# Moving a routing table's scatters on GpSimd, and routing steps into a normalising chain on VectorE, in a graph layer with a mixture of experts

## Chip, cores, metric

One NeuronCore of one Trainium2 chip. The metric is the device time of one execution in microseconds (us), taken as the median of several runs. Engines: PE (TensorE), DVE (VectorE), ACT (ScalarE), POOL (GpSimd), SP (SyncE, which here only issues DMAs).

## What is computed

```python
# x: 2048 x 512, 32768 edges (src, dst, weight), sorted by dst
x = x + relu(segment_sum(edge_weight * (layernorm(x) @ W)[dst], src) + bias)     # graph layer
xf = layernorm(x)                                                               # 2048 x 512
scores = sigmoid(xf @ gate_w.T); top_scores, top_idx = top_k(scores, 2)         # 64 experts
top_scores = top_scores / (sum(top_scores) + 1e-20) * 2.5
# each (token, choice) pair takes the next place of its expert; places from 1024 up are dropped
y = (silu(x_e @ w1[e]) * (x_e @ w3[e])) @ w2[e]                                 # per expert, H = 256
x = x + silu(xf @ sw1) * (xf @ sw3) @ sw2 + sum_k(top_scores_k * y_k)           # shared and routed
```

All data are float32.

## The kernel before

The program is one hand-written instruction stream per engine; semaphores order them. Products of full accuracy use operands split in a high and a low part (`mm3`, L285: three matmuls).

**Sorting, 0 to 230 us.** Edges are sorted by source, partly by 112 indirect scatters on POOL (L438), while PE forms `hw = layernorm(x) @ W` and stores it to DRAM.

**Blocks, 230 to 640 us.** 16 blocks of 128 nodes. POOL gathers 256 tiles of 128 edge rows from DRAM into a ring of 24 (L459). For each block every engine runs `aggregate(b)`, a loop over groups of four edge tiles ("quads", mostly 5 in a block), and then `boundary(b)`. In the loop DVE makes, twice for a quad, `row_oh` (L1146), the low part of the weighted rows `gw_lo` (L1148) and `row_w` (L1152); PE multiplies (L671, L672, L675). In `boundary(b)` PE computes the router's logits of block b-1, the shared expert's first products of b-1 and its second of b-3, and turns the normalised rows of block b (L654). DVE adds the aggregate to the rows (L1179, `x1_done`), normalises them by the chain bn_stats, bn_aggr and twelve instructions on one column (L1183 to L951, each link waiting for the one before through the semaphore of a `Steps` object), writes `xn` (L1192), and then does two routing steps: `place(b-2)`, which turns the counts of earlier pairs into each pair's rank in its expert and makes `lanes`, and `choose(b-1)`, which takes the two best experts. PE's `record` waits for `lanes_ready`, its `precede` for `choice_ready`. Blocks 0 to 3 are unrolled, 4 to 15 are a loop with register addresses.

**Transition, 640 to 690 us.** `boundary(16)` to `boundary(19)` finish the pipeline. DVE makes the table of the first 128 pairs of each expert (`rows_tab`, semaphore `tables`), and `spare_tiles` (L1217) lays out tiles for pairs of rank 128 and more ("far" pairs).

**Experts, 660 to 1060 us.** 64 tiles, one for each expert (with these inputs no expert needs a spare tile). For tile t POOL gathers its token rows (`x_gather`, L471, four buffers, waiting for `ext_ready`), PE turns them (L687), multiplies with the expert's weights, DVE and ACT split weights and activations, ACT copies the result out (L886, `ey_evac`), and POOL scatters it (`y_scatter`, L475). POOL's order is written out: the gather of tile t, the scatter of tile t-4, and in two of three tiles one `far_scatter` (L466), which writes 128 records of two words to `far_dram`; 32 of them, up to tile 47. Records of pairs with a rank below 128 get an index past the bound there and aren't written. The last four tiles (60 to 63) read their table from `far_dram`: SP waits for `far_done`, reads four small pieces (L389, the place of each by one register load, L388) and only then issues those tiles' weights; POOL waits for `far_in` (L510).

**Tail.** The scattered results are read back and added.

Of the kernel before, what the change touches and what calls it, by code (L numbers as in the profile page):

```python
# [4 lines left out]
fp32 = mybir.dt.float32  # L5
f32r = mybir.dt.float32r
bf16 = mybir.dt.bfloat16
i32 = mybir.dt.int32
# [5 lines left out]
P = 128  # L14
# [39 lines left out]
FAR = 1 << 16  # L54
FIXED_STEPS = EXPERTS // DEEP - 2
FAR_TILES = TOPK * TILES * 3 // 2
# [24 lines left out]
def build_program(nc, x, src, dst, edge_weight, gnn_w, gnn_bias, gate_w, w1, w3, w2, sw1, sw3, sw2, out):  # L81
    ctx = ExitStack()
    with ctx:
# [11 lines left out]
        far_dram = nc.dram_tensor("far_dram", [EXPERTS * CAP, TOPK], u32).ap()  # L95
# [121 lines left out]
        def split_views(t):  # L217
# [47 lines left out]
        far_filled, far_known, far_made, far_done, far_in = (  # L265
            sem("far_filled"), sem("far_known"), sem("far_made"), sem("far_done"), sem("far_in"))
# [54 lines left out]
        def _(sp):  # L321
# [64 lines left out]
            with sp.Fori(FIXED_STEPS, middle) as g:  # L386
                for c in range(2 * DEEP, 3 * DEEP):
                    where = sp.value_load(tile_row[0:1, 1, bass.ds(DEEP * g + c, 1)], min_val=0, max_val=EXPERTS * CAP // P - 1)  # L388
                    sp.dma_start(rows_tab[:, bass.ds(DEEP * g + c, 1), :],  # L389
                                 far_dram.rearrange("(l p) j -> p l j", p=P)[:, bass.ds(where, 1), :]).then_inc(far_in, 16)  # L390
# [15 lines left out]
        def _(pool):  # L406
# [54 lines left out]

            pool.wait_ge(xn2_stored, 16 * TILES)
            pool.wait_ge(tables, 1)

            def far_scatter(n):
                pool.indirect_dma_start(far_dram, bass.IndirectOffsetOnAxis(far_i[:, n // TOPK, n % TOPK:n % TOPK + 1], 0),  # L466
                                        far_rec[:, n // TOPK, n % TOPK], None,
                                        bounds_check=EXPERTS * CAP - 1, oob_is_err=False).then_inc(far_done, 16)
# [19 lines left out]
            for t in range(PLAIN_TILES):  # L488
                pool.wait_ge(ext_ready, t + 1)
                x_gather(t % DEEP, rows_tab[:, t, 0:1])  # L490
                if t >= Y_LAG:
                    pool.wait_ge(ey_evac, t - Y_LAG + 3)
                    y_scatter(t % 2, rows_tab[:, t - Y_LAG, 1:2])
                if t == 0:
                    pool.wait_ge(tables, 2)
                    pool.iota(far_rec[:, :, 0, 0].bitcast(i32), [[P, TILES]], base=0, channel_multiplier=1)
                    pool.iota(far_rec[:, :, 1, 0].bitcast(i32), [[P, TILES]], base=0, channel_multiplier=1)
                    pool.iota(far_rec[:, :, 0, 1].bitcast(i32), [[2 * P, TILES]], base=0, channel_multiplier=2)
                    pool.iota(far_rec[:, :, 1, 1].bitcast(i32), [[2 * P, TILES]], base=1, channel_multiplier=2
                              ).then_inc(far_made, 1)  # L500
                if t == 1:
# [864 lines left out]
```

## Time and profile before

| | |
|---|---|
| median of 3 runs | 1109.06 us (1106.16 to 1109.17) |
| profiled execution | 1103.78 us, its span 1101.6 us |
| busy, share of the span | PE 83%, DVE 76%, ACT 49%, POOL 59% |
| DMA | 225.01 MB, mean 204 GB/s |
| chain that ended last | PE 28%, DVE 18%, POOL 17%, issue 14%, DMA 13% |

The span runs from the first to the last instruction of the program; the execution's own time is 2.2 us longer. The median lies 5.3 us above the profiled execution. Busy shares are means over stages with different limits, and a matmul's end is modelled, so that a busy PE may be a waiting one. Idle time in brackets stands ahead of an instruction, with what ended it.

### The profile page before, as it was taken

Reading aid. Unit: us, or ns where it says so; the run is one execution under the profiler, and the core shown is the slowest. Engines: PE = TensorE matmul, PEld = TensorE weight load, DVE = VectorE, ACT = ScalarE, POOL = GpSimd, SP = SyncE. Lnnn points to the kernel's source line nnn. Section 1 sums busy time; section 2 is a strip of 40 time slices with the busy share of each in tenths; the row PEclk is TensorE's granted clock in tenths of the full one; section 3 lists DMA queues with packets and bytes.
Section 4 is the critical chain, followed back from the end, with each engine's and each line's share of the span. In section 5 each row is a group of like instructions: output and inputs, shape, how many; then the busy total and the mean of one; then the engine's idle time right before and its main releaser. Section 6 shows DMA issues by size and latency. Waiting matters only on the chain.

```text
span 1101.6 us, 17957 instructions
## 1 busy us (share of the span) xinstructions
PE 912.8 (83%) x3675; PEld 634.9 (58%) x3676; DVE 838.2 (76%) x1802; ACT 539.1 (49%) x936; POOL 654.2 (59%) x566
## 2 busy tenths in 40 slices
PE   2099998369999999999999986889888988899850
PEld 0056655136566666666666665667676766676640
DVE  7988889257777777777777746787877787778657
ACT  0078878123333333333333214677767777677640
POOL 1377777677756756666666002677777676656630
PEclk9999999689999999999999988999999999999985
DMA  9254011377755655555555254788878888888729
GB/s 343 77 136 154 30 40 30 97 209 211 212 159 166 197 149 174 170 169 170 169 171 170 83 208 153 276 294 309 317 280 300 297 315 302 293 305 283 270 92 390
DMA packets 86045, 225.01 MB, mean 204 GB/s; under 512 B 19743, under 2 KB 29855, under 8 KB 85506
## 3 DMA queue, kind: packets, MB, share of 16 engines
q1 hardware_dynamic: 45042, 131.62, 33.4%
q0 software_dynamic: 35328, 84.20, 25.9%
q10 hardware_dynamic: 5648, 8.92, 2.3%
q14 instruction: 20, 0.16, 0.1%
q8 instruction: 7, 0.11, 0.1%
HBM read 202.38 MB, written 39.06 MB: 219 GB/s over the span
## 4 chain that ended last, share of the span: by engine, by line
PE 28%; DVE 18%; POOL 17%; issue 14%; DMA 13%; ACT 4%; DVEq 4%; ACTq 0%; POOLq 0%; SPq 0%
POOL sort_dram L438 11%; DMA rows<-xn_dram,rec 11%; PE psum L675 9%; PE psum L287 4%; PE psum L288 3%; PE psum L289 3%; PE psum L671 3%; PE psum L672 3%; ACT sw_hi L856 3%; POOL far_dram L466 2%; PE psum L687 2%; POOL ys_dram L475 1%; POOL rows L459 1%; DVE gw_lo L1148 1%; ACT scratch L886 1%
## 5 line engine op out<-in xcount | busy, mean ns | idle before, releaser
L459 POOL DMA_INDIRECT rows<-hw_dram,scan x256 | 258.5, 1010 | 143.7 <-issue 75.8
L823 ACT ACTIVATE gw_hi<-rows,scan x158 | 110.8, 720 | 280.0 <-PE psum L672 251.1
L287 PE MATMUL psum<-sw_hi,xt_hi 128*128 128x512 f32 x448 | 188.6, 421 | 4.1 <-DVE acc L1173 3.7
L288 PE MATMUL psum<-sw_hi,xt_lo 128*128 128x512 f32 x448 | 181.0, 404 | 0.0
L289 PE MATMUL psum<-sw_lo,xt_hi 128*128 128x512 f32 x448 | 180.8, 404 | 0.0
L438 POOL DMA_INDIRECT sort_dram<-rec,rows x112 | 125.4, 1119 | 69.2 <-DVEq L1000 35.3
L675 PE MATMUL psum<-rows,row_w 128*128 x316 | 165.9, 607 | 0.0
L475 POOL DMA_INDIRECT ys_dram<-scratch,rec x56 | 92.9, 1658 | 86.5 <-ACT scratch L886 72.1
L1270 DVE TENSOR_TENSOR sw_lo<-rows,sw_hi 128x2048 fp32r<-128x2048 f32 x48 | 110.0, 2292 | 43.1 <-ACT sw_hi L856 43.1
L1148 DVE SCALAR_TENSOR_TENSOR gw_lo<-rows,scan,gw_hi x158 | 118.2, 748 | 32.3 <-issue 16.6
L471 POOL DMA_INDIRECT rows<-xn_dram,rec x60 | 91.8, 1530 | 63.8 <-issue 63.6
L671 PE MATMUL psum<-gw_hi,row_oh 128*128 x158 | 105.2, 666 | 22.0 <-DVE gw_lo L1148 22.0
L287 PEld LDWEIGHTS psum<-sw_hi,xt_hi 128*128 128x128 f32 x448 | 87.5, 195 | 21.8 <-DVE xt_lo L1169 4.1
L289 PEld LDWEIGHTS psum<-sw_lo,xt_hi 128*128 128x128 f32 x448 | 86.8, 194 | 21.3
L288 PEld LDWEIGHTS psum<-sw_hi,xt_lo 128*128 128x128 f32 x448 | 87.0, 194 | 17.5
L856 ACT CAST sw_hi<-rows 128x2048 fp32r<-128x2048 f32 x48 | 91.1, 1898 | 0.0
L671 PEld LDWEIGHTS psum<-gw_hi,row_oh 128*128 128x128 f32 x158 | 30.4, 192 | 87.1 <-issue 87.1
L687 PE MATMUL psum<-ident,rows 128*128 128x128 f32 x256 | 46.4, 305 | 37.8 <-DMA rows<-xn_dram,rec 33.3
L1146 DVE TENSOR_SCALAR row_oh<-onehot,scan 128x128 fp32r (+1 forms) x158 | 46.8, 296 | 36.3 <-issue 33.7
L879 ACT ACTIVATE hid<-psum 128x256 f32<-128x256 f32 x64 | 24.7, 385 | 92.7 <-PE psum L289 92.7
L675 PEld LDWEIGHTS psum<-rows,row_w 128*128 128x128 f32 x316 | 60.1, 194 | 15.8
L466 POOL DMA_INDIRECT far_dram<-rec x32 | 52.0, 1624 | 28.0 <-issue 28.0
(245 smaller groups left out, 1866.2 us busy)
## 6 DMA issues: line engine op xcount, KB each, us to landing
rows<-in_L_ffn_w_dram SPq DMA_DIRECT2D x144, 512.0 KB, 5.4
scan<-in_L_ffn_w_dram SPq DMA_DIRECT2D x48, 512.0 KB, 5.7
ys_dram<-zeros SPq DMA_DIRECT2D x4, 2048.0 KB, 8.4
rows<-ys_dram SPq DMA_DIRECT2D x12, 512.0 KB, 7.7
acc<-in_x_dram SPq DMA_DIRECT2D x1, 4096.0 KB, 13.7
hw_dram<-scratch ACTq DMA_DIRECT2D x16, 256.0 KB, 3.2
rows<-hw_dram,scan POOLq DMA_INDIRECT x256, 3.7
xn_dram<-scratch ACTq DMA_DIRECT2D x16, 256.0 KB
```

The lines of the kernel that those rows point to most:

```text
L287: pe.matmul(o, a_hi, b_hi, start=first, stop=False)
L288: pe.matmul(o, a_lo, b_hi, start=False, stop=False)
L289: return pe.matmul(o, a_hi, b_lo, start=False, stop=last)
L438: pool.indirect_dma_start(sort_dram, bass.IndirectOffsetOnAxis(slot_index[:, c:c + 1], 0), scatter_rec[:, c], None).then_inc(scatter_done[ ...
L459: pool.indirect_dma_start(ring[:, PAIR * j + r], None, hw_dram, bass.IndirectOffsetOnAxis(sdst[:, t:t + 1], 0)).then_inc(gathered[j], 16)
L475: pool.indirect_dma_start(ys_dram, bass.IndirectOffsetOnAxis(index, 0), xn[:, s], None, bounds_check=YROWS - 1, oob_is_err=False).then_inc ...
L671: pe.matmul(psum[:, 0], row_oh[:, s], g_hi[:, slot, :], start=False, stop=True, skip_group_check=True)
L675: pe.matmul(psum[:, 0], row_w[:, s], ring[:, bass.ds((q % QUADS_RING) * QUAD + (2 * s + 1), 1), :], start=False, stop=True, skip_group_che ...
L823: nc.scalar.activation(g_hi[:, bass.ds(((q + b) % 2) * 2 + s, 1), :], ring[:, bass.ds((q % QUADS_RING) * QUAD + 2 * s, 1), :], ACT.Copy, s ...
L856: nc.scalar.copy(w13_hi[s], w_raw[d][:, 0:KD * 2 * H]).then_inc(w13h, 1)
L1148: v.scalar_tensor_tensor(g_lo[:, slot, :], ring[:, bass.ds((q % QUADS_RING) * QUAD + 2 * s, 1), :], sew[:, split], g_hi[:, slot, :].bitcas ...
L1270: v.tensor_tensor(w13_lo[s], w_raw[c % DEEP][:, 0:KD * 2 * H], w13_hi[s].bitcast(fp32), ALU.subtract).then_inc(w13l, 1)
```

## The change

1. **Far records.** `far_dram` is laid out by rank first and expert second, so that a pair's index is rank x 64 + expert; every pair of rank below 1024 is now written, not the far ones alone. The index is made in `place` (`place_first`, one more instruction for a block), the five instructions that made it in `spare_tiles` go. On POOL the 32 scatters stand behind the last gather of edge rows and ahead of the first `x_gather`, each pair of them waiting for the `lanes_ready` of its block. SP reads a piece by two register loads (part and expert).
2. **Routing steps.** The steps of `place(b-2)` and `choose(b-1)` stand between the links of the chain of block b (`norm_and_route`), ahead of `xn`. `boundary(16)` keeps the old order.
3. **Transition on DVE.** `spare_tiles` stands behind `split13(0, 0)`, `split13(0, 1)` ahead of `boundary(19)`.

```diff
-                    where = sp.value_load(tile_row[0:1, 1, bass.ds(DEEP * g + c, 1)], min_val=0, max_val=EXPERTS * CAP // P - 1)
+                    part = sp.value_load(tile_row[0:1, 1, bass.ds(DEEP * g + c, 1)], min_val=0, max_val=FAR_PARTS - 1)
+                    e = sp.value_load(tile_row[0:1, 0, bass.ds(DEEP * g + c, 1)], min_val=0, max_val=EXPERTS - 1)
...
+            pool.wait_ge(far_filled, 16)
+            pool.wait_ge(far_made, 1)
+            for b in range(TILES):
+                pool.wait_ge(lanes_ready, b + 1)
+                for k in range(TOPK):
+                    pool.indirect_dma_start(far_dram, bass.IndirectOffsetOnAxis(far_i[:, b, k:k + 1], 0), far_rec[:, b, k], None,
+                                            bounds_check=EXPERTS * CAP - 1, oob_is_err=False).then_inc(far_done, 16)
+
             pool.wait_ge(xn2_stored, 16 * TILES)
             pool.wait_ge(tables, 1)
...
             for t in range(PLAIN_TILES):
                 pool.wait_ge(ext_ready, t + 1)
                 x_gather(t % DEEP, rows_tab[:, t, 0:1])
+                if t == Y_LAG:
+                    pool.wait_ge(tables, 2)
                 if t >= Y_LAG:
                     pool.wait_ge(ey_evac, t - Y_LAG + 3)
                     y_scatter(t % 2, rows_tab[:, t - Y_LAG, 1:2])
-                if t == 0:
...
-                if t == 1:
-                    pool.wait_ge(far_filled, 16)
-                    pool.wait_ge(far_known, 1)
-                    pool.wait_ge(far_made, 1)
-                if t < FAR_TILES and t % 3:
-                    far_scatter(t - 1 - t // 3)
...
+            def place_first(b):
+                sp_.wait()
+                v.scalar_tensor_tensor(far_i[:, bass.ds(b, 1), :].rearrange("p a k -> p (a k)"),
+                                       rank_of(b), float(EXPERTS), own_of(b), ALU.mult, ALU.add)
...
+            def norm_and_route(b):
...
+                if ranked:
+                    place_product(b - 2)
+                v.wait_ge(x1_done, b + 1)
+                hold(v)
+                sk.add(v.bn_stats(stats[:, 0], row(b)))
+                if ranked:
+                    place_rank(b - 2)
+                sk.wait()
+                hold(v)
+                sk.add(v.bn_aggr(mv[:, 0], stats[:, 0]))
+                if ranked:
+                    place_first(b - 2)
...
+                sk.add(v.tensor_scalar(guess.bitcast(i32), a0.bitcast(i32), 1, None, ALU.logical_shift_right))
+                if chosen:
+                    choose_best(b - 1)
+                sk.wait()
...
+            boundary(TILES + 1)
             split13(0, 0)
+            spare_tiles()
             boundary(TILES + 2)
             x_low(0, 0)
+            split13(0, 1)
             boundary(TILES + 3)
-            split13(0, 1)
-            spare_tiles()
             step(0, 0)
```

How the instructions stand, at three places. **DVE, boundary of block 3** (the last unrolled one; the loop has the same order with register instructions between). `stats`, `mv`, `newton`, `rstd` belong to the chain, `rec` and `route_r` to the routing. Before:

```order
L1179 SCALAR_TENSOR_TENSOR acc<-psum,acc 128x512 [waits agg_ready]
L1183 BN_STATS stats<-acc 128x6 [waits x1_done]
L1186 BN_AGGR mv<-stats 128x2 [waits dve_block]
L939 TENSOR_SCALAR mv<-mv 128x1 [waits dve_block]
...
L951 TENSOR_SCALAR rstd<-rstd 128x1 [waits dve_block]
L1192 TENSOR_SCALAR scratch<-acc,mv,rstd 128x512 [waits t2_ready,xn2_stored,dve_block]
L1122 TENSOR_TENSOR scratch<-route_r,psum 128x128 [waits before_ready]
L1124 TENSOR_REDUCE rec<-scratch 128x2 [waits dve_place]
...
L1112 TENSOR_TENSOR route_r<-rec,iota_f 128x128 [waits recorded,dve_choose]
L1114 TENSOR_TENSOR scratch<-route_r 128x64 [waits dve_choose]
```

Now:

```order
L1269 SCALAR_TENSOR_TENSOR acc<-psum,acc 128x512 [waits agg_ready]
L1141 TENSOR_TENSOR scratch<-route_r,psum 128x128 [waits before_ready]
L1179 BN_STATS stats<-acc 128x6 [waits x1_done]
L1146 TENSOR_REDUCE rec<-scratch 128x2 [waits dve_place]
L1184 BN_AGGR mv<-stats 128x2 [waits dve_block]
L1154 SCALAR_TENSOR_TENSOR rec<-rec 128x2 [waits dve_place]
...
L1121 TENSOR_TENSOR route_r<-rec,iota_f 128x128 [waits recorded,dve_choose]
L1214 SCALAR_TENSOR_TENSOR newton<-rstd,newton 128x1 [waits dve_block]
L1216 SCALAR_TENSOR_TENSOR rstd<-newton,rstd 128x1 [waits dve_block]
L1127 TENSOR_TENSOR scratch<-route_r 128x64 [waits dve_choose]
L1220 TENSOR_SCALAR rstd<-rstd 128x1 [waits dve_block]
L1274 TENSOR_SCALAR scratch<-acc,mv,rstd 128x512 [waits t2_ready,xn2_stored,dve_block]
```

The ten routing instructions stood behind `xn` and now stand ahead of it, with one more (L1154).

**POOL, from the last edge gathers to the first tiles.** Before:

```order
L459 DMA rows<-hw_dram,scan 128x512 x3
L471 DMA rows<-xn_dram,rec 128x512 [waits ext_ready,tables,xn2_stored]
...
L471 DMA rows<-xn_dram,rec 128x512 [waits ext_ready]
L466 DMA far_dram<-rec 65536x2 [waits far_made,far_known,far_filled]
L471 DMA rows<-xn_dram,rec 128x512 [waits ext_ready]
L466 DMA far_dram<-rec 65536x2
L471 DMA rows<-xn_dram,rec 128x512 [waits ext_ready] x2
L475 DMA ys_dram<-scratch,rec 4096x512 [waits ey_evac]
```

Now:

```order
L459 DMA rows<-hw_dram,scan 128x512 x3
...
L472 DMA far_dram<-rec 73728x2 [waits lanes_ready,far_made,far_filled]
L472 DMA far_dram<-rec 73728x2
L472 DMA far_dram<-rec 73728x2 [waits lanes_ready]
...
L479 DMA rows<-xn_dram,rec 128x512 [waits ext_ready,tables,xn2_stored]
L479 DMA rows<-xn_dram,rec 128x512 [waits ext_ready] x4
L483 DMA ys_dram<-scratch,rec 4096x512 [waits ey_evac,tables]
```

No scatter of far records stands between the tiles any more, and all 32 stand ahead of the first tile's gather.

**DVE, transition.** `sw_lo` 128x2048 is `split13`, `hid` 128x256 is `gated` of tile 0, which PE's next transposition waits for. Before, from `boundary(18)` on:

```order
L1282 TENSOR_TENSOR xt_lo<-psum,xt_hi 128x512 [waits exh_ready]
L1173 TENSOR_TENSOR acc<-acc,psum 128x512 [waits y_ready]
L1270 TENSOR_TENSOR sw_lo<-scan,sw_hi 128x2048 [waits w13h]
L1221 SCALAR_TENSOR_TENSOR rec<-rec 128x32
...
L1247 TENSOR_TENSOR texp_f<-texp_f,scratch 128x1 [waits dve_tiles]
L1282 TENSOR_TENSOR xt_lo<-psum,xt_hi 128x512 [waits exh_ready]
L1276 TENSOR_TENSOR sw_lo<-rows,sw_hi 128x1024 [waits w2h]
L1294 TENSOR_TENSOR hid<-hid,psum 128x256 [waits sil_ready]
```

Now:

```order
L1354 TENSOR_TENSOR xt_lo<-psum,xt_hi 128x512 [waits exh_ready]
L1342 TENSOR_TENSOR sw_lo<-scan,sw_hi 128x2048 [waits w13h]
L1263 TENSOR_TENSOR acc<-acc,psum 128x512 [waits y_ready]
L1354 TENSOR_TENSOR xt_lo<-psum,xt_hi 128x512 [waits exh_ready]
L1348 TENSOR_TENSOR sw_lo<-rows,sw_hi 128x1024 [waits w2h]
L1366 TENSOR_TENSOR hid<-hid,psum 128x256 [waits sil_ready]
```

The layout of the spare tiles left this stretch (it stands ahead of `boundary(18)` now) and one addition (L1263) moved behind `split13`.

## Rows read from the trace of the kernel before

**Rows 1.** Windows: us, busy of each engine, PE clock, DMA share, GB/s.

```profile
450.00:500.00 50.00, 48.34 (x193) 31.58 (x192) 39.46 (x115) 17.10 (x26) 30.30 (x31) 1.00 0.57 166
...
985.00:1010.00 25.00, 23.33 (x110) 18.56 (x110) 20.69 (x21) 19.37 (x28) 13.99 (x9) 1.00 0.92 320
```

**Rows 2.** Timeline from block 8's boundary to block 9's, DVE and PE: start, us, instruction, idle before.

```profile
442.94 0.69 DVE L1179 SCALAR_TENSOR_TENSOR acc<-psum,acc 128x512 f32 x1
...
447.37 0.61 DVE L1192 TENSOR_SCALAR scratch<-acc,mv,rstd 128x512 f32 x1 [0.21 <-DVE rstd L951]
...
451.17 0.23 DVE L1114 TENSOR_TENSOR scratch<-route_r  x1 [0.19 <-DVE route_r L1112]
...
453.06 0.65 PE L654 MATMUL psum<-ident,scratch 128*128 128x128 f32 x4
...
453.64 0.28 DVE L1146 TENSOR_SCALAR row_oh<-onehot,scan 128x128 fp32r x1 [2.25 <-issue]
...
455.18 0.49 PE L671 MATMUL psum<-gw_hi,row_oh 128*128 x1 [0.82 <-DVE gw_lo L1148]
...
469.40 0.69 DVE L1179 SCALAR_TENSOR_TENSOR acc<-psum,acc 128x512 f32 x1
```

**Rows 3.** Waits from 250 to 640 us: engine, line, releaser: total, times, longest.

```profile
POOL rows L459 <- SPq L355: 63.3, 12, 8.1
...
PE psum L671 <- DVE gw_lo L1148: 11.6, 13, 1.1
```

**Rows 4.** Timeline of the transition, DVE and PE.

```profile
661.74 0.69 DVE L1169 TENSOR_TENSOR xt_lo<-psum,xt_hi 128x512 fp32r<-128x512 f32 x1 [3.10 <-ACT xt_hi L843]
...
671.35 0.18 DVE L1221 SCALAR_TENSOR_TENSOR rec<-rec 128x32 f32<-128x32 f32 x1
...
674.90 0.69 DVE L1282 TENSOR_TENSOR xt_lo<-psum,xt_hi 128x512 fp32r<-128x512 f32 x1
...
676.64 0.41 DVE L1294 TENSOR_TENSOR hid<-hid,psum 128x256 f32<-128x256 f32 x1
...
677.11 0.49 PE L705 MATMUL psum<-ident,hid 128*128 128x128 f32 x1 [7.61 <-DVE hid L1294]
```

**Rows 5.** Chain that ended last, among the experts: start, us, what.

```profile
729.76 0.61 ACT scratch L886
...
733.12 1.74 POOL far_dram L466
...
735.16 7.02 DMA rows<-xn_dram,rec
...
748.25 0.50 ACT scratch L886
```

**Rows 6.** Timeline of PE: transposition of tiles 0, 5, 48, 59.

```profile
660.92 0.28 PE L687 MATMUL psum<-ident,rows 128*128 128x128 f32 x1
...
696.77 0.39 PE L687 MATMUL psum<-ident,rows 128*128 128x128 f32 x1 [1.02 <-DMA rows<-xn_dram,rec]
...
961.28 0.39 PE L687 MATMUL psum<-ident,rows 128*128 128x128 f32 x1 [0.73 <-DMA rows<-xn_dram,rec]
...
1023.93 0.28 PE L687 MATMUL psum<-ident,rows 128*128 128x128 f32 x1
```

**Rows 7.** Timeline of POOL: last edge gather and first token gather.

```profile
605.56 0.96 POOL L459 DMA_INDIRECT rows<-hw_dram,scan  x1 [0.30 <-issue]
652.33 1.03 POOL L471 DMA_INDIRECT rows<-xn_dram,rec  x1 [45.81 <-issue]
```

**Rows 8.** The far scatters by tile: durations ns min/median/max, first and last start.

```profile
L466 POOL DMA_INDIRECT far_dram<-rec x32: 981/1732/2016, 673.5 to 953.7; - x32
```

**Rows 9.** Timeline of SP and POOL at the last four tiles.

```profile
1014.45 4.77 SPq L389 DMA_DIRECT2D rec<-far_dram  x4
...
1021.95 1.22 POOL L513 COPY stage<-rec 128x1 uint32 x1
```

**Rows 10.** SP's far reads, line L389: time from issue to landing.

```profile
DMA to landing us min/median/max: 2.0/2.8/3.2
```

More of the change, by code:

```diff
@@ L1125, in place @@
+            def place_first(b):
+                sp_.wait()
+                v.scalar_tensor_tensor(far_i[:, bass.ds(b, 1), :].rearrange("p a k -> p (a k)"),
+                                       rank_of(b), float(EXPERTS), own_of(b), ALU.mult, ALU.add)
                 if not (isinstance(b, int) and b < 1):
                     v.wait_ge(recorded, b)
[L1127 to L1130 removed]
@@ L1131, in place, with place_second @@
-                last.then_inc(lanes_ready, 1)
-                assert sp_.n == PLACE_STEPS
+                place_lanes(b, 0)
+            def place_second(b):
+                place_lanes(b, 1).then_inc(lanes_ready, 1)
+                assert sp_.n == PLACE_STEPS
+            def place(b):
+                place_product(b)
+                place_rank(b)
+                place_first(b)
+                place_second(b)
+            def norm_and_route(b):
+                ranked, chosen = within(b, 2), within(b, 1)
+                guess, o = newton[:, 3, 0:1], rstd[:, 0:1]
+                a0, a1, a2 = mv[:, 0, 1:2], newton[:, 1, 0:1], newton[:, 2, 0:1]
+                sk.base, sk.n = b * NORM_STEPS, 0
+                if ranked:
[11 more added lines that the diff above has]
+                sk.wait()
+                sk.add(v.tensor_scalar(a0, a0, EPS, None, ALU.add))
+                if ranked:
+                    place_second(b - 2)
+                sk.wait()
+                sk.add(v.tensor_scalar(a1, a0, 0.25, None, ALU.mult))
+                sk.add(v.tensor_scalar(a2, a0, 0.0625, None, ALU.mult))
+                sk.add(v.tensor_scalar(guess.bitcast(i32), a0.bitcast(i32), 1, None, ALU.logical_shift_right))
+                if chosen:
+                    choose_best(b - 1)
+                sk.wait()
+                sk.add(v.tensor_scalar(o.bitcast(i32), guess.bitcast(i32), -1.0, float(RSQRT_GUESS), ALU.mult, ALU.add))
+                sk.wait()
+                sk.add(v.scalar_tensor_tensor(guess, o, a0, o, ALU.mult, ALU.mult))
+                if chosen:
+                    choose_index(b - 1)
+                sk.wait()
+                sk.add(v.scalar_tensor_tensor(o, guess, -3.0, o, ALU.add, ALU.mult))
+                sk.wait()
+                sk.add(v.scalar_tensor_tensor(guess, o, a1, o, ALU.mult, ALU.mult))
+                if chosen:
+                    choose_own(b - 1)
+                sk.wait()
+                sk.add(v.scalar_tensor_tensor(o, guess, -3.0, o, ALU.add, ALU.mult))
+                if chosen:
+                    choose_pair(b - 1)
+                sk.wait()
+                sk.add(v.scalar_tensor_tensor(guess, o, a2, o, ALU.mult, ALU.mult))
+                sk.wait()
+                sk.add(v.scalar_tensor_tensor(o, guess, -3.0, o, ALU.add, ALU.mult))
+                if chosen:
+                    choose_both(b - 1)
+                sk.wait()
+                sk.add(v.tensor_scalar(o, o, -0.125, None, ALU.mult))
+                sk.wait()
+                assert sk.n == NORM_STEPS, sk.n
@@ L1214, in _ @@
             v.sem_inc(tables, 1)
-            boundary(TILES + 1)
             def spare_tiles():
```

98 lines of the change are left out of this document (46 added, 52 removed).

## Prediction

> **What bounds the kernel now.** I read the page's 40 slices first, then the chain that ended last, then timelines of the stages where the change acts.
>
> In the blocks (230 to 640 us) the windows show PE busy 48.3 of 50 us and DVE 39.5 [rows 1], so PE looks like the bound. The timeline says otherwise. After block 8's aggregate DVE adds it at 442.94, ends the chain and writes `xn` at 447.37, goes on with routing until 451.40, and starts the next block's `row_oh` at 453.64; PE, which had turned `xn` at 453.06, sits idle 0.82 us until DVE's `gw_lo` lets L671 start at 455.18 [rows 2]. The next addition follows 14.2 us after that, at 469.40, a block of 26.46 us [rows 2]. So DVE is late at the start of an aggregate: 13 such waits, 11.6 us in all [rows 3]. `xn` itself is early: written at 447.98, used at 453.06, 5.1 us of cover [rows 2].
>
> In the transition PE stands still 7.61 us until `gated` of tile 0 starts on DVE at 676.64; ahead of it DVE did `spare_tiles`, 671.35 to 674.90 [rows 4].
>
> Among the experts the chain of work goes round through ACT's copy of a result, POOL's scatter, a far scatter (1.74 us), the token gather (7.02 us to landing), PE, and ACT again: 729.76 to 748.25, 18.49 us for three tiles [rows 5]. PE waits for the gather at tile 5 and at tile 48 [rows 6]. From tile 5 to 48 there are 43 steps in 264.51 us, 6.15 each; from 48 to 59, where POOL issues no far scatter any more, 11 steps in 62.65 us, 5.70 each [rows 6]. The last far scatter starts at 953.7 [rows 8]; all else is the same in both parts. So the kernel has its own measurement of experts without far scatters.
>
> **The change part by part.**
>
> *Experts.* Two of three tiles lose a far scatter, 1.74 us with 0.30 us of issue ahead of it (the gap that POOL's instructions show, [rows 7]), 2.04 us off a loop of 18.49 us that spans three tiles. The loop alone would give (18.49 - 2.04) / 3 = 5.48 us a tile. The other end is no gain, 6.15, should something else hold the step. I take 5.70, the row of this same work: 54 steps from tile 5 to 59 take 327.16 us now [rows 6] and 54 x 5.70 = 307.8 then: **-19.4 us** (0 to -31).
>
> *Block boundaries.* Routing behind `xn` takes 447.98 to 451.40, 3.4 us [rows 2]. Moved between links that wait for each other, its steps fill idle engine time, while one instruction (`place_first`, as small as the one-column links) comes on top. What is saved lies between nothing (each step only lengthens the chain) and 3.4 us; the trace of before has no interleaved chain. The chain from the addition to `xn` takes 4.43 us [rows 2] for 14 instructions between, most of one column, so much of it is waiting, and I estimate that half to two thirds of the 3.4 is saved. Only the first 0.8 to 0.9 us can count: then PE is the later one, with its shared expert. So PE's 13 waits go and no more, with the 14.2 us from L671 to the next addition left as they are: **-11.6 us** [rows 3] (0 to -13). `xn` comes later, by at most the 3.4 us that now stand ahead of it, under 5.1 us of cover: nothing. New waits in the chain are for `before_ready` and `recorded`, ended a block earlier, and `logits_ready`, whose matmuls PE does first after the aggregate: nothing. A shorter block asks for gathers sooner; POOL waits 63.3 us for free buffers in this stage [rows 3], so it can.
>
> *POOL's 32 scatters.* They go behind the last edge gather (605.56, done 606.52) and ahead of the first token gather (652.33), 45.8 us idle [rows 7]; both ends come some 11 us earlier, the idle time stays. An edge gather issues every 0.96 + 0.30 = 1.26 us [rows 7], 32 of them 40 us: they fit. The last pair waits for block 15's `lanes_ready`, which comes before `tables`, for which the token gather waits anyway. Two rows disagree on the price of a scatter: 0.98 us at the least and 1.73 us at the median, among the experts [rows 8]. At 1.73 + 0.30 the 32 take 65 us, 19 too many. I take the lower price, since the edge gathers, issued while DVE works on blocks, are nearest in place: **0** (up to +15).
>
> The Trainium skill (SBUF — State Buffer, Who interferes with whom) says that a DVE instruction in a two-port mode and a GpSimd one shut each other out for a whole instruction, so that a DMA issued on GpSimd waits for its descriptors. By that rule the scatters would be slow wherever DVE is busy, and the sum would have the +15. In this trace edge gathers keep 0.96 us while DVE is busy, so I give it a chance below and no place in the sum.
>
> *Transition.* `spare_tiles`, 3.55 us [rows 4], moves ahead of `boundary(18)`, where DVE is idle 3.10 us [rows 4] and the layout is five instructions shorter. One addition of 128x512 (0.69 us, as L1179 in [rows 2], 0.6 to the next start) comes into its old place. `gated` comes 3.55 - 0.6 = 2.95 us earlier and PE with it, being idle only for that: **-3.0 us** (0 to -3.6). The gathers of tiles 2 and 3 no longer stand behind the first far scatter (673.5, [rows 8]).
>
> *SP's far reads.* Four reads go out in 4.77 us, 1.47 us apart [rows 9], about 1.1 of it for the register load and its arithmetic. A second load for each adds 4 x 1.1 = 4.4 us. The last read lands at some 1018.9 + 2.0 [rows 9, 10] = 1020.9; POOL takes up the late tiles at 1021.95, behind the wait for `far_in`. So POOL would wait until about 1025.3, and its gathers of tiles 60 to 63 follow one another on POOL: **+3.1 us** (0 to +4.4). The weights of tile 60, behind these reads on SP, come later too, but the wait for the token rows is longer. The fill of `far_dram` grows from 512 to 576 KB, on ACT's queue near 210 us, with nothing waiting: nothing.
>
> Sum: -19.4 - 11.6 - 3.0 + 3.1 = -30.9 us. The profiled execution would take 1103.78 - 30.9 = 1072.9. The median lies 5.3 us above the profiled one: 1109.06 - 30.9 = **1078.2 us**. Its own range, with POOL's scatters hidden: 1070 to 1086.
>
> **Rivals.**
>
> *A. The interleaved chain is no shorter* (the routing steps' own waits line up behind the chain's, two semaphores in turn). For it: PE busy 97% in the blocks, register instructions between all of them. Against: two independent chains. No gain in the blocks: 1078.2 + 11.6 = 1090.
>
> *B. The experts are held elsewhere.* With more work per time the DMA engines, 0.92 busy and 320 GB/s in the fast stretch [rows 1], lengthen the gathers, or ACT and DVE's splitting sets the step. A step of 5.9 instead of 5.70 costs 54 x 0.2 = 11: 1089. Other way round, the loop of 5.48 holds: 54 x 0.22 = 12 less, 1066.
>
> *C. POOL's scatters are late* (2.03 us each, as among the experts and by the page's rule). 65 - 46 = 19 us too long; the first token gather has some 4 us to spare (issued 652.33, used 660.92 [rows 6, 7], landing between): +15, 1093.
>
> *D. Slower than before,* the same place: all 30.9 us are lost if the first gather comes 35 us late, that is if 32 scatters need 46 + 35 = 81 us, 2.5 us each or more. The dearest one seen is 2.02 + 0.30 [rows 8]. DMA with 4096 writes of 8 bytes instead of almost none could hold the token gathers behind them in POOL's queue and do the same. Against: it needs more than any row. Some 1115.
>
> *E. The change doesn't do what it says:* if waits of the moved steps eat all that is gained, the time stays at 1109.
>
> **How the numbers follow.** Forecast 0.60; A 0.12; B slow 0.10, B fast 0.06; C 0.07; D 0.03; E 0.02. The predicted time is the forecast's. Below 1066 and above 1092 lie C, D, E and little else, some 0.15: range 1066 to 1092. A measurement of this kernel can tell 0.3%, 3.3 us, from no change. Faster: all but D and E, 0.95; same 0.02; slower 0.03.
>
> **What would show it.** Blocks: PE's waits for L1148's successor gone, the distance of two additions in the loop 25.6 us instead of 26.5, DVE now waiting for PE (`split_used`) at a block's start. POOL: 32 scatters at 1.3 us each, done before the first token gather. Transition: PE's wait of 7.61 near 4.7. Experts: 5.7 us a tile throughout. Late tiles: POOL waiting 3 us for `far_in`. Wrong it would be if scatters on POOL ran past `tables`, or if the step among the experts stayed at 6.1 with PE waiting for something other than token rows.

## The result, and the profile after

The changed kernel takes 1058.86 us, median of 4 runs (1057.60 to 1061.64), beside 1108.05 for the kernel before (1106.16 to 1109.17): ratio 0.9561, 95% interval 0.9534 to 0.9588. That is 49.2 us less, where 30.9 were forecast, and 1058.86 lies below the range of 1066 to 1092. Two further comparisons gave 1060.66 beside 1107.10 and 1060.46 beside 1108.50.

The profiled execution took 1061.64 us, so between the two profiled executions there are 42.1 us (1103.78 to 1061.64). The page of the changed kernel: span, PE's busy time, the chain that ended last by engine, and the group of PE's additions into an aggregate (before, that group had 22.0 us of idle time ahead of it).

```profile
span 1059.8 us, 17986 instructions
...
PE 907.1 (86%) x3675; PEld 630.3 (59%) x3676; DVE 826.8 (78%) x1813; ACT 538.7 (51%) x936; POOL 639.6 (60%) x566
...
PE 48%; POOL 15%; DMA 11%; DVE 11%; issue 9%; ACT 5%; POOLq 0%; DVEq 0%; ACTq 0%; SPq 0%
...
L668 PE MATMUL psum<-gw_hi,row_oh 128*128 x158 | 104.9, 664 | 10.0 <-DVE gw_lo L1238 10.0
```

That group waits 12.0 us less for `gw_lo`, about the 11.6 of the 13 waits of [rows 3]; between 250 and 640 us none is left.

The boundary of block 8 in DVE's timeline and PE's (start, us, instruction, idle before), against [rows 2]:

```profile
434.75 0.69 DVE L1269 SCALAR_TENSOR_TENSOR acc<-psum,acc 128x512 f32 x1
435.36 0.28 DVE L1141 TENSOR_TENSOR scratch<-route_r,psum 128x128 f32<-128x128 f32 x1
...
440.23 0.23 DVE L1127 TENSOR_TENSOR scratch<-route_r  x1
...
440.72 0.55 DVE L1274 TENSOR_SCALAR scratch<-acc,mv,rstd 128x512 f32 x1 [0.20 <-DVE rstd L1220]
443.19 0.29 DVE L1236 TENSOR_SCALAR row_oh<-onehot,scan 128x128 fp32r x1 [1.93 <-issue]
...
460.30 0.69 DVE L1269 SCALAR_TENSOR_TENSOR acc<-psum,acc 128x512 f32 x1
```

```profile
444.86 0.65 PE L651 MATMUL psum<-ident,scratch 128*128 128x128 f32 x4
445.66 0.50 PE L663 MATMUL psum<-bias_hi,one_r 1*128 1x512 f32 x1
446.09 0.50 PE L668 MATMUL psum<-gw_hi,row_oh 128*128 x1
```

`xn` starts 5.97 us after the addition instead of 4.43, but the next `row_oh` 8.44 us after it instead of 10.70: the interleaving saves 2.26 us of DVE's time. PE starts its aggregate with no wait, and the block is 25.55 us instead of 26.46. The waits turned round, as forecast: now DVE waits for PE to give a slot back (a wait on `split_used`).

```profile
DVE row_oh L1236 <- PE psum L669: 16.4, 15, 2.8
```

POOL's far scatters, by line (durations in ns, min/median/max, first and last start in us), and POOL's timeline where they end:

```profile
L472 POOL DMA_INDIRECT far_dram<-rec x32: 981/982/1061, 594.3 to 636.6; - x32
```

```profile
635.32 0.98 POOL L472 DMA_INDIRECT far_dram<-rec  x1 [2.46 <-DVE route_r L1149]
636.61 0.99 POOL L472 DMA_INDIRECT far_dram<-rec  x1 [0.30 <-issue]
637.94 1.05 POOL L479 DMA_INDIRECT rows<-xn_dram,rec  x1 [0.35 <-issue]
```

All 32 keep the low price, and the last pair waits for the last block's lanes. The first token gather comes 24.28 us after block 15's addition (613.66); before it was 652.33 - 628.17 = 24.16. Tile 0's transposition (below) comes 646.47 - 613.66 = 32.81 us after it, before 32.75, so the 4096 writes hold no gather back either. They cost nothing.

Tiles 0, 5, 48 and 59 on PE's timeline, against [rows 6]:

```profile
646.47 0.65 PE L684 MATMUL psum<-ident,rows 128*128 128x128 f32 x4
...
678.09 0.64 PE L684 MATMUL psum<-ident,rows 128*128 128x128 f32 x4
...
917.53 0.65 PE L684 MATMUL psum<-ident,rows 128*128 128x128 f32 x4
...
978.03 0.75 PE L684 MATMUL psum<-ident,rows 128*128 128x128 f32 x4
```

From tile 5 to 59 it is 299.94 us instead of 327.16, 5.55 a tile and not 5.70. PE's waits for token rows over just these steps (total, times, longest), before and then after:

```profile
PE psum L687 <- DMA rows<-xn_dram,rec: 32.3, 27, 3.1
```

```profile
PE psum L684 <- DMA rows<-xn_dram,rec: 6.1, 9, 1.1
```

The wait for token rows fell by 32.3 - 6.1 = 26.2 us, of the 27.2 that the stage lost.

Where the 41.8 us of span went, stage by stage (additions of blocks 0 and 15, transpositions of tiles 5 and 59 as marks):

| stage | before | after | measured | forecast |
|---|---|---|---|---|
| start to block 0's addition | 237.72 | 239.35 | +1.6 | 0 |
| block 0 to block 15 | 390.45 | 374.31 | -16.1 | -11.6 |
| block 15 to tile 5 | 68.60 | 64.43 | -4.2 | -3.0 |
| tile 5 to tile 59 | 327.16 | 299.94 | -27.2 | -19.4 |
| tile 59 to the end | 77.67 | 81.77 | +4.1 | +3.1 |

The first and the last row lie within what these stretches differ by from trace to trace: over all traces here the start takes 237.7 to 240.3 us, though no edit of the experiments touches it, and tile 59 to the end takes 77.7 to 81.7 us in the nine traces whose late tiles are those of the changed kernel, its own 81.7 being the longest.

Of the 15 steps from block to block, thirteen are 0.9 to 1.1 us shorter, as forecast, and one is unchanged. The other, from block 2 to block 3, took 23.84 us before and 19.95 now. Windows of that block (us, busy PE, PEld, DVE, ACT, POOL, then PE's clock, DMA share, GB/s), before and then after:

```profile
296.00:299.00 3.00, 1.23 (x4) 0.78 (x5) 1.99 (x5) 0.00 (x0) 2.29 (x2) 0.94 0.71 220
299.00:302.00 3.00, 3.00 (x6) 1.67 (x5) 1.96 (x6) 0.72 (x1) 2.21 (x3) 0.50 0.60 175
```

```profile
295.00:299.00 4.00, 4.00 (x16) 2.46 (x16) 3.46 (x9) 1.45 (x2) 3.09 (x4) 1.00 0.69 202
299.00:302.00 3.00, 3.00 (x11) 1.64 (x9) 2.66 (x8) 2.19 (x4) 2.39 (x3) 1.00 0.69 194
```

Before, PE stood there twice, 1.05 us ahead of its bias (at 296.73) and 1.04 ahead of L671 (at 298.27), and then ran at half clock (0.50, the 1.2 GHz level): 6 matmuls in 3 us instead of 11. Without the waits the clock stays at 1.00.

### The profile page after: what moved, and what is told of

Same layout as the page of the kernel before. It is cut to its first block, busy times and chain, and to the rows that moved or that the text cites. A ratio compares the mean times of both kernels' runs of the same rounds, so it can differ in the third digit from the quotient of the medians.

```text
span 1059.8 us, 17986 instructions
## 1 busy us (share of the span) xinstructions
PE 907.1 (86%) x3675; PEld 630.3 (59%) x3676; DVE 826.8 (78%) x1813; ACT 538.7 (51%) x936; POOL 639.6 (60%) x566
## 4 chain that ended last, share of the span: by engine, by line
PE 48%; POOL 15%; DMA 11%; DVE 11%; issue 9%; ACT 5%; POOLq 0%; DVEq 0%; ACTq 0%; SPq 0%
PE psum L672 12%; POOL sort_dram L438 11%; PE psum L285 8%; DMA rows<-xn_dram,rec 8%; PE psum L287 7%; PE psum L286 7%; ACT sw_hi L853 4%; PE psum L668 4%; PE psum L669 3%; DVE sw_lo L1342 2%; POOL ys_dram L483 2%; PE psum L684 2%; POOL rows L459 1%; DMA rows<-xn_dram,stage 1%; DVE scan L969 1%
## 5 line engine op out<-in xcount | busy, mean ns | idle before, releaser
L483 POOL DMA_INDIRECT ys_dram<-scratch,rec x56 | 83.0, 1482 | 131.3 <-ACT scratch L883 106.8
L1238 DVE SCALAR_TENSOR_TENSOR gw_lo<-rows,scan,gw_hi x158 | 118.4, 750 | 33.1 <-issue 17.9
L479 POOL DMA_INDIRECT rows<-xn_dram,rec x60 | 103.0, 1717 | 23.1 <-issue 18.1
L669 PE MATMUL psum<-gw_lo,row_oh 128*128 x158 | 63.7, 403 | 0.0
L575 PE MATMUL psum<-rows,hid 128*128 128x512 f32 x128 | 59.5, 609 | 0.0
```

The costliest lines, as they stand in the source:

```text
L483: pool.indirect_dma_start(ys_dram, bass.IndirectOffsetOnAxis(index, 0), xn[:, s], None, bounds_check=YROWS - 1, oob_is_err=False).then_inc ...
L1238: v.scalar_tensor_tensor(g_lo[:, slot, :], ring[:, bass.ds((q % QUADS_RING) * QUAD + 2 * s, 1), :], sew[:, split], g_hi[:, slot, :].bitcas ...
```

## Experiments

Theory, from these rows: (1) the interleaving is worth what PE waited at the boundaries and what the clock lost behind the waits; (2) the far scatters alone delayed the token rows; (3) the late tiles lose time to SP's far reads or to POOL. The changed kernel is the base of every edit. Tile marks are those of the table.

**The chain and the routing apart.** The nine `if ranked:` and `if chosen:` calls leave `norm_and_route`.

```diff
                     v.tensor_scalar(xn[:, 0], row(b), mv[:, 0, 0:1], rstd[:, 0:1], ALU.subtract, ALU.mult
                                     ).then_inc(xn2_ready, 1)
+                    if within(b, 2):
+                        place(b - 2)
+                    if within(b, 1):
+                        choose(b - 1)
```

> The routing steps stand behind xn again, all else as in the changed kernel. Theory: the blocks give 14.5 us of the gain (addition of block 15 at 613.66 instead of 628.17), of which 11 to 12 are PE's own waits at L668 and the rest what follows a wait (block 2 of the kernel before: clock 0.50 from 299 to 302 right behind two waits of 1.05 us). So the block is 26.4 us again instead of 25.56, the addition of block 15 comes at 626 to 629, PE waits 11 to 15 us for gw_lo, block 2 takes 23 to 24 us instead of 19.95 with a low clock behind its wait, the experts stay at 5.55 a tile, and the time is 1058.9 + 13 to 15 = 1072 to 1074. Rival: the blocks' gain beyond 11.6 came from the start and the scatters, not the chain: 1070. Second rival: part of the experts' gain comes from the blocks (DVE's phase): 1077 or more, with 5.6 to 5.7 a tile.

Measured: 1076.89 us (1072.55 to 1080.62) beside 1109.33, ratio 0.9702 (0.9642 to 0.9761). Two additions of the loop, PE's waits in the blocks, and the window behind the waits of block 2:

```profile
446.13 0.69 DVE L1250 SCALAR_TENSOR_TENSOR acc<-psum,acc 128x512 f32 x1
...
472.88 0.69 DVE L1250 SCALAR_TENSOR_TENSOR acc<-psum,acc 128x512 f32 x1
```

```profile
PE psum L668 <- DVE gw_lo L1219: 15.2, 14, 1.2
```

```profile
301.00:304.00 3.00, 3.00 (x6) 1.76 (x6) 2.15 (x5) 0.72 (x1) 2.13 (x3) 0.50 0.63 187
```

The block is 26.75 us, 1.2 more than interleaved and 0.3 more than in the kernel before; its routing holds one instruction more (`place_first`), so this is not quite the kernel before. Block 2 takes 23.88 us and the half clock is back. Block 15's addition comes at 633.43, 19.8 us later than in the changed kernel and later than I expected; from there to tile 5 it is 64.48 us, and tiles 5 to 59 take 300.97. So the interleaving is worth some 16 to 18 us by the medians (against the changed kernel's 1060.66, 1060.46 and 1058.86), more than 11.6, and it gives nothing to the experts: the second rival is out.

**All far scatters among the experts again.**

```diff
-                for k in range(TOPK):
-                    pool.indirect_dma_start(far_dram, bass.IndirectOffsetOnAxis(far_i[:, b, k:k + 1], 0), far_rec[:, b, k], None,
...
+                if t % 3 and t - 1 - t // 3 < TOPK * TILES:
+                    far_scatter(t - 1 - t // 3)
```

> All 32 far scatters stand among the experts again, two to every three tiles, all else as in the changed kernel. Theory: they alone account for the experts' gain: steps from tile 5 to 59 take 325 to 330 us instead of 299.9 (6.06 a tile), PE waits some 30 us for token rows instead of 6, the granted clock falls to about 0.98 there, the gathers of tiles 2 and 3 are late by some us; the time is 1058.9 + 27 to 30 = 1086 to 1089. Rival: the scatters cost only the 19.4 us that I forecast (54 x 0.36), and the other 8 came from gathers that start earlier: 1078 to 1080.

Measured: 1093.96 us (1090.86 to 1101.14) beside 1109.33, ratio 0.9878 (0.9809 to 0.9948). Tiles 5 to 59 take 330.53 us. PE's waits over them, and the window (PE's clock is the third number from the end):

```profile
PE psum L691 <- DMA rows<-xn_dram,rec: 34.1, 29, 2.7
```

```profile
682.00:1012.00 330.00, 290.23 (x1294) 227.48 (x1294) 255.92 (x270) 236.91 (x323) 222.80 (x137) 0.97 0.82 292
```

The experts' gain is undone entirely, through the wait for token rows, 34.1 instead of 6.1 us: 30.6 us for 32 scatters, 0.96 each. (Here each writes its 128 records, where the kernel before wrote almost none; its stage took 327.16.) The time is above what I expected by some 5 us. Of the 33.1 us between the profiled executions, 30.6 lie here, 1.8 ahead of block 15 and 2.0 from there to tile 5, and 1.2 come back behind tile 59. By the medians the scatters are worth 33 to 35 us, which with the interleaving's 16 to 18 is about the whole gain of 49.2.

**Half of them.** 16 early, 16 beside tiles 1 to 24; then, in a second kernel, the 16 beside tiles 25 to 47 (`16 <= t - 1 - t // 3` as the condition).

```diff
+                    if TOPK * b + k < 16:
+                        far_scatter(TOPK * b + k)
...
+                if t % 3 and t - 1 - t // 3 < TOPK * TILES - 16:
+                    far_scatter(16 + t - 1 - t // 3)
```

> 16 far scatters early, 16 among the experts, beside tiles 1 to 24. It tells why 5.70 a tile (tiles 48 to 59 of the kernel before) was too much. Theory, a wake: behind the last scatter the queue of late scatters and gathers takes some tiles to clear, so tiles 26 to 36 go at 5.6 to 5.75 and tiles 37 to 59 at 5.55; tiles 5 to 24 at 6.0 to 6.1. Rival 1, chance: 11 steps spread by some 0.1 a tile, so tiles 26 to 36 and 37 to 59 both lie at 5.5 to 5.6 from the first step. Rival 2, a different steady pace: 5.70 as far as tile 59, since something set at the start (gathers that are early) holds the 5.55. Time by theory and rival 1: 1058.9 + 13 to 15 = 1072 to 1074; by rival 2: 1078.

> 16 far scatters early, the other 16 among the experts beside tiles 25 to 47, so that the last one stands where it stood in the kernel before. Tiles 5 to 24 at 5.55, tiles 26 to 47 at 6.1 to 6.3. It asks again for the 5.70 a tile of tiles 48 to 59. By chance (11 steps spread by 0.1): 5.5 to 5.6 there. By a rhythm of three tiles that the scatters leave behind and that lasts: 5.65 to 5.75, though behind tile 24 in the run with the first half it was 5.52 at once. Time by either: within 3 us of the run with the first half, 1074 to 1080.

Measured: 1076.96 us (1075.92 to 1078.62) beside 1109.33, ratio 0.9720 (0.9666 to 0.9775), and 1074.65 us (1071.10 to 1076.97) beside 1107.10, ratio 0.9716 (0.9672 to 0.9760). Pace by stretch, us a tile, from PE's transpositions:

| kernel | tiles 5 to 24 | 26 to 37 | 37 to 48 | 48 to 59 |
|---|---|---|---|---|
| before | 6.25 | 6.03 | 6.20 | 5.70 |
| changed | 5.57 | 5.51 | 5.63 | 5.50 |
| all among | 6.15 | 6.23 | 6.39 | 5.66 |
| first half among | 6.19 | 5.52 | 5.90 | 5.56 |
| second half among | 5.53 | 6.07 | 6.15 | 5.56 |

Behind the last scatter the pace is 5.52 and 5.56, so 5.70 is not the pace without scatters. It need not be plain chance either. In the kernel before, PE's waits in tiles 49 to 59 fall on tiles 49, 51, 52 and 55 (1.26, 0.23, 0.60 and 1.26 us), and with all scatters among the experts on the same four (0.84, 0.27, 0.82 and 1.01); the last of them, before and then there:

```profile
1002.18 0.75 PE L687 MATMUL psum<-ident,rows 128*128 128x128 f32 x4 [1.26 <-DMA rows<-xn_dram,rec]
```

```profile
990.58 0.75 PE L691 MATMUL psum<-ident,rows 128*128 128x128 f32 x4 [1.01 <-DMA rows<-xn_dram,rec]
```

That is 3.3 and 2.9 us. With the second half alone it is tiles 49 and 55 (1.06 and 0.45), and in the seven traces that have neither scatters behind tile 24 nor another order of the late tiles it is 0 to 1.2 us. So some delay seems to last for eight tiles behind 32 scatters and to fade; no run with a longer stretch behind them shows it apart from chance. Single late gathers weigh as much in such a stretch: in the first-half kernel tiles 37 to 48 go at 5.90 because one step takes 8.03 us, 2.77 of it a wait for token rows, and the next 6.56. That kernel is slower than I expected by that much.

**SP's far reads behind the weights of tiles 60 to 63.** They fetch rows for tiles from 64 on, which these inputs don't need, and not for tiles 60 to 63 as the description of the kernel before says; POOL's wait for `far_in` stands ahead of tiles 60 to 63 all the same. One increment of `far_in` ahead lets POOL's first group go without them.

```diff
+            sp.sem_inc(far_in, 16 * DEEP)
...
             with sp.Fori(FIXED_STEPS, middle) as g:
-                for c in range(2 * DEEP, 3 * DEEP):
...
                 for c in range(DEEP, 2 * DEEP):
...
+                for c in range(2 * DEEP, 3 * DEEP):
...
```

> SP's four far reads stand behind the weight loads of tiles 60 to 63 instead of ahead of them (they fetch rows for tiles 64 on; POOL waits for each group of reads one group of tiles later). In the changed kernel the weights of tile 60 are issued at 976.6, 10.3 us behind the last ones of tile 59, while the DMA engines are 0.17 busy, and tile 60 takes 9.91 us. Theory: these 10 us on SP are the late tiles' loss. Weights of tile 60 then go out some 8 us earlier, tile 60 takes 5.5 to 6.5 us, the time is 1058.9 - 4 to 7 = 1052 to 1055. Rival: POOL is what is late there (the result scatter of tile 54 at 971.5 after 4.3 us idle, copies of indices between gathers): tile 60 stays above 8 us and the time falls by under 2.

Measured: 1059.33 us (1058.30 to 1062.50) beside 1109.33, ratio 0.9553 (0.9500 to 0.9607). SP's timeline at that place, in the changed kernel and then here:

```profile
966.33 0.33 SPq L370 DMA_DIRECT2D rows<-in_L_ffn_w_dram  x1
969.49 6.21 SPq L388 DMA_DIRECT2D rec<-far_dram  x4
976.61 0.82 SPq L365 DMA_DIRECT2D rows<-in_L_ffn_w_dram  x2
```

```profile
969.91 0.33 SPq L370 DMA_DIRECT2D rows<-in_L_ffn_w_dram  x1
972.12 0.81 SPq L365 DMA_DIRECT2D rows<-in_L_ffn_w_dram  x2
```

The weights of tile 60 follow 2.2 instead of 10.3 us behind those of tile 59, and the step to tile 60 takes 6.52 us instead of 9.91. But the step to tile 59 takes 7.78 instead of 5.12, with PE waiting 2.60 us for its rows, and the time is that of the changed kernel. The theory fell: moving SP's reads gave the late tiles nothing.

**POOL's index copies merged**, on top of the edit before: both indices of a late tile are copied together ahead of its gather, and the last four scatters' in one go.

```diff
+                    pool.tensor_copy(stage[:, DEEP + s:DEEP + s + 1],
+                                     rows_tab[:, bass.ds(DEEP * i + (PLAIN_TILES - Y_LAG + s), 1), 1]).then_inc(xstaged, 1)
                     pool.wait_ge(xstaged, DEEP * i + (s + 1))
...
-                    y_scatter_late(i, s)
+                    pool.wait_ge(ey_evac, DEEP * i + (PLAIN_TILES - Y_LAG + 3 + s))
+                    y_scatter(s % 2, stage[:, DEEP + s:DEEP + s + 1])
```

> On top of the far reads behind the weights: POOL copies both indices of a late tile together, one handshake in place of two, and the last four result scatters have their indices copied in one go. In the changed kernel POOL's part for tiles 60 to 63 has eight copies of 0.2 to 2.2 us with 0.9 us behind each, and the gathers of tiles 60 and 63 are the ones PE waits for (3.99 and 2.30 us). Theory: POOL is what is late in the last four tiles (moving the reads alone gave nothing). Each late tile loses 1.1 to 3 us on POOL and each of the last scatters 1.1: from tile 59 to the end 4 to 8 us less, the time 1051 to 1055. Rival: the gathers are late by the DMA queue (8.8 us to landing for tile 60), not by POOL: only the last scatter's 1.1 us is gained, 1057 to 1059.

> The kernel with far reads behind the weights and merged index copies, again, to see whether its 3 us hold with more runs. Theory: POOL's copies cost the late tiles 6 us (64.7 instead of 71.3 us from tile 59 to the end), so 3 to 6 us less than the changed kernel. Rival: chance, within 1.5 us.

Measured: 1057.46 us (1056.43 to 1058.48), ratio 0.9557 (0.9514 to 0.9599), beside the changed kernel's 1060.66 and 0.9572 (0.9526 to 0.9617); with more runs 1055.20 (1054.53 to 1059.10), ratio 0.9529 (0.9500 to 0.9558), beside 1060.46 and 0.9556 (0.9525 to 0.9586). Tiles 60 to 63 on PE, in the changed kernel and in the second run of this one:

```profile
987.94 1.13 PE L684 MATMUL psum<-ident,rows 128*128 128x128 f32 x4 [3.99 <-DMA rows<-xn_dram,stage]
994.43 0.75 PE L684 MATMUL psum<-ident,rows 128*128 128x128 f32 x4
1000.12 0.74 PE L684 MATMUL psum<-ident,rows 128*128 128x128 f32 x4
1007.77 1.06 PE L684 MATMUL psum<-ident,rows 128*128 128x128 f32 x4 [2.30 <-DMA rows<-xn_dram,stage]
```

```profile
985.75 0.64 PE L685 MATMUL psum<-ident,rows 128*128 128x128 f32 x4
991.62 0.65 PE L685 MATMUL psum<-ident,rows 128*128 128x128 f32 x4
996.84 0.75 PE L685 MATMUL psum<-ident,rows 128*128 128x128 f32 x4
1002.75 0.75 PE L685 MATMUL psum<-ident,rows 128*128 128x128 f32 x4 [0.19 <-DMA rows<-xn_dram,stage]
```

From tile 59 to 63 it is 22.0 us (1002.75 - 980.74) instead of 29.7; 2.2 of these 7.7 us were lost just ahead, where the step to tile 59 takes 7.33 us instead of 5.12, as with the reads moved alone. POOL's copies, with 0.9 us of handshake each, cost the late tiles some 3 to 5 us (merged copies with the reads still ahead of the weights were not tried). They stand in the kernel before too, with the same 0.9 us, so they are a further gain and not what the change had added. Both comparisons give 3 to 5 us less than the changed kernel, though the intervals of the ratios overlap. By the medians it is the fastest kernel here.

**The table of spare tiles**, back behind the split of tile 1, and in a third place, DVE's gap of 5.51 us.

```diff
             split13(0, 0)
-            spare_tiles()
             boundary(TILES + 2)
             x_low(0, 0)
-            split13(0, 1)
             boundary(TILES + 3)
+            split13(0, 1)
+            spare_tiles()
```

> The changed kernel once more, beside the other three on the same chip, as their measure. 1057 to 1062; block 15 added at 613 to 615, 5.5 to 5.6 us a tile from tile 5 to 59, some 74 us from tile 59 to the last instruction of the busy engines.

> DVE's table of spare tiles stands behind the split of tile 1 again, ahead of the first expert step; all else as in the changed kernel. Theory: gated of tile 0 comes 2.9 us later and PE with it, nothing takes it back, so the time is 2.5 to 3.5 us over the changed kernel beside it, with the blocks and the step per tile unchanged. Rival: the 3 us lie under the wait for the weights and for the results that POOL has to scatter, and are taken back by tile 5: within 1 us.

> The changed kernel beside the next three on the same chip: 1057 to 1062.

> The changed kernel with the table of spare tiles back behind the split of tile 1, again. From block 15's addition to tile 5 it took 64.3 us, the changed kernel 64.4 and 65.4, the kernel before 68.6. Theory, the table's place is worth nothing: within 1 us of the changed kernel beside it, 64 to 66.5 us to tile 5. Rival: it is worth the 3 us forecast, hidden last time by one half-clock spell of PE that did not come: 2 to 3 us slower, some 67 us to tile 5 when the spells fall as in the changed kernel.

> As the kernel with merged copies, with DVE's table of spare tiles put behind the first tile's low part, where DVE is idle 5.51 us ahead of the split of tile 1, instead of ahead of boundary(18), which it delays (647.35 instead of 644.40 in the two orders seen). Theory: the cover of 3.10 us that I read from the kernel before was really there only because PE was at half clock ahead of it; with the table in the longer gap boundary(18) comes 1.5 to 3 us earlier, and the time is 1.5 to 3 us below the kernel with merged copies. Rival: PE's half-clock spells of 3.4 us set the transition, and DVE's order does not matter: within 1 us.

Measured: changed 1060.66 (1057.04 to 1061.57) and table back 1060.18 (1058.25 to 1064.17) in one comparison; changed 1060.46 (1056.99 to 1062.61), table back 1061.18 (1060.08 to 1062.72) and table in the gap, with merged copies, 1057.59 (1054.36 to 1058.58) in the other. `gated` of tile 0 releases PE in the changed kernel and with the table back (second comparison):

```profile
659.68 0.70 PE L702 MATMUL psum<-ident,hid 128*128 128x128 f32 x2 [4.65 <-DVE hid L1366]
```

```profile
661.50 0.71 PE L702 MATMUL psum<-ident,hid 128*128 128x128 f32 x2 [7.25 <-DVE hid L1366]
```

With the table back, PE waits 2.60 us more, and tile 5 comes 67.21 us after block 15's addition instead of 64.18. So the local price of 3.0 is right in this pair. At the end of the kernel 0.7 us of it are left in this comparison and none in the other, but the runs overlap (1056.99 to 1062.61 for the changed kernel, 1058.25 to 1064.17 with the table back), so how much of it reaches the end is not settled; behind tile 59 this execution is 2.2 us shorter. In the first comparison the table back showed 64.32 us to tile 5: there PE's granted clock stayed at 1.00 from 628 us to its wait for `gated`, where the changed kernel had 0.89 (628 to 659 us, second comparison). The third place gives nothing beyond the merged copies.

## Why the prediction was wrong

*Directions* held: every term moved the way the sum had it, and each measured stage is larger than its term, in gain or in loss. Three steps were off by more than 4 us: the experts by 7.8 us, the carry from one execution to the median by 8, the blocks by 4.5. No single one would have taken the time out of the range.

*Experts: the step that failed.* "I take 5.70, the row of this same work" took an 11-step stretch as the kernel's pace without scatters. That stretch holds 3.3 us of waits for token rows, 0.30 a tile. With these waits taken out the step is nearly the same everywhere: (62.65 - 3.3) / 11 = 5.40 in the stretch, (327.16 - 32.3) / 54 = 5.46 before, (299.94 - 6.1) / 54 = 5.44 after. So PE's own pace was 5.4 to 5.5, the loop's 5.48 [rows 5] stood in the text as the other end, and what had to be asked was how much wait is left: 0.11 a tile, not 0.30. The pace is 5.55. So 19.4 was forecast and 27.2 measured. Rival B's fast case (1066) came nearest for this stage, though not by its mechanism: PE waits 6.1 us for token rows in 54 tiles, so the loop through POOL does not set the step. The runs with half of the scatters show 5.52 and 5.56 behind the last one: the stretch was not a pace, and part of its waits may be what the scatters ahead of it had left.

*Block boundaries: mis-sized, -11.6 forecast, -16.1 measured.* The 13 waits went as forecast, 0.9 us each, and rival A with them; thirteen steps gained 12.3 us. The upper bound of 13 was wrong, since it counted the waits alone. In block 2 PE also waited 1.05 us ahead of its bias, which the row of L671's waits doesn't hold, and ran at half clock behind: 3.9 us for that block. Running the chain apart brought both back. The estimate that the interleaving saves half to two thirds of 3.4 us was right (2.26).

*POOL's scatters: 0, right.* They kept 0.98 us while DVE was 15.40 of 20 us busy (594 to 614); rivals C and D fell with that. The rule of the Trainium skill (SBUF — State Buffer, Who interferes with whom) that I had weighed against this is about DVE instructions in a two-port mode, so "wherever DVE is busy" took it too wide; which instructions ran in such a mode no trace here shows. A wait for the DVE instruction under way is there all the same (last section). The scatters paid nothing for it, since none started with more than 0.6 us of a DVE instruction left. The reason that I gave, edge gathers at 0.96 us, was their median: they took up to 1.45 us, and the 54 of the kernel before that started under `gw_lo` (0.75 us long) ended 0.83 to 0.85 us behind it.

*Transition: -3.0, right in its place* (PE's wait 7.61 before, 4.66 after) *and not visible at the end:* undoing it cost 0.7 us and nothing, within what runs of one kernel differ by. In the sum it should have been an upper end. The rest of the 4.2 measured lies between `gated` and tile 5: 19.7 us before, 18.3 after, 19.2 with all scatters among the experts.

*SP's far reads: +3.1 forecast, +4.1 measured: luck, by the wrong mechanism.* (The working itself gives 1025.3 - 1021.95 = 3.35.) A second register load adds (6.21 - 4.77) / 3 = 0.48 us from one read to the next and not 1.1 [rows 9], and POOL did not wait for `far_in`. In two traces with both register loads, the first half among the experts and the table back (first comparison), the step to tile 60 takes 6.73 us, as in the kernel before (6.69). In the changed kernel it takes 9.91: tile 60's gather starts on POOL 1.05 us behind tile 59's transposition and takes 2.83 us, where it was 0.16 and 1.05 before; it starts under a split of DVE (last section). Over the nine traces the step takes 6.7 to 10.7 us, so where POOL and DVE meet there, and not the reads, is likely what the 4.1 holds. Moving the reads alone gave nothing.

*From one execution to the median.* I added 5.3 us because the profiled execution of before was that much below the shown median. The changed kernel's profiled execution stood 2.8 us above its own. So of the 19.3 us by which 1078.2 missed 1058.86, about 8 are this; the other 11.3 are the stages (1072.9 against 1061.64). Over all comparisons the timed runs of the kernel before lie between 1101.91 and 1114.96 us, those of the changed kernel between 1056.99 and 1062.61: the one execution that I had read was a fast one of a kernel whose time varies more. What made it fast no trace here shows.

## What to carry to other kernels

Before a stretch of the trace is taken as the pace after a change, take the waits out of it and out of the rest: if the remainder is the same everywhere, the new pace is that remainder plus the waits that will be left, not the mean of a dozen steps. A wait of TensorE can cost more than its length when the granted clock falls behind it, so its bound is not the sum of waits. Work given to a queue that was idle, in time and at a known price, was free here; the same work inside a loop through POOL, a gather and PE cost nearly a microsecond each time. The price of a DMA issued on POOL is to be read together with the DVE instruction that is under way when it starts.

## What was not expected of the hardware

Two waits of about 1 us each, 1.5 us apart, were followed by 3 us at half clock (0.50) in the kernel before and again with the chain apart. In the experts the mean granted clock was 0.98 before, 0.97 with all scatters back and 1.00 without them.

A DMA issued on POOL showed two prices: 0.98 us for a far scatter between blocks, 1.73 for the same scatter among the experts [rows 8]. The token gathers' median rose from 1.05 us before to 1.75 in the changed kernel, their mean less, from 1.53 to 1.72 (before, then after):

```profile
L471 POOL DMA_INDIRECT rows<-xn_dram,rec x60: 1003/1049/2639, 652.3 to 1016.4; - x60
```

```profile
L479 POOL DMA_INDIRECT rows<-xn_dram,rec x60: 992/1752/3083, 637.9 to 972.8; - x60
```

The dearer issue did not show in the step. What sets the price can be read in the traces. DVE splits each tile's weights by a `tensor_tensor` on `sw_lo`, with both inputs in SBUF. A gather or scatter that POOL starts while such a split is under way ends 0.85 to 0.93 us behind the end of the split, however long that takes (1588 of them from 640 us on, in 14 traces); the other 286 take 0.98 to 1.06 us. A far scatter and a gather of the kernel before, then tile 60's gather in the changed kernel:

```profile
732.78 1.21 DVE L1276 TENSOR_TENSOR sw_lo<-scan,sw_hi 128x1024 fp32r<-128x1024 f32 x1
733.12 1.74 POOL L466 DMA_INDIRECT far_dram<-rec  x1 [0.30 <-issue]
735.16 1.05 POOL L471 DMA_INDIRECT rows<-xn_dram,rec  x1 [0.30 <-issue]
735.58 2.29 DVE L1270 TENSOR_TENSOR sw_lo<-rows,sw_hi 128x2048 fp32r<-128x2048 f32 x1 [1.26 <-ACT sw_hi L856]
```

```profile
978.71 2.29 DVE L1342 TENSOR_TENSOR sw_lo<-rows,sw_hi 128x2048 fp32r<-128x2048 f32 x1 [1.29 <-ACT sw_hi L853]
979.08 2.83 POOL L479 DMA_INDIRECT rows<-xn_dram,stage  x1 [0.89 <-POOL stage L510]
```

The first ends 0.87 us behind its split, the second started ahead of one and pays nothing, the third ends 0.91 behind. In the kernel before 28 of the 60 token gathers start under a split, in the changed kernel 55. That is read from the order of the two engines; no edit moved a split.
